# One more look-ahead projection inside the recurrence scan of a four-layer block, with the TensorE wait on hT moved ahead of the first late projection

### Which function is being tuned?

```python
# layer 1, H = 32 heads, S = 8 channels per head, 256 steps
r = (xr @ Wr.T).reshape(B, L, H, S)
k = (xk @ Wk.T).reshape(B, L, H, S)
v = (xv @ Wv.T).reshape(B, L, H, S)
g = silu(xg @ Wg.T)
def step(s, inp):
    k_l, v_l, w_l, r_l = inp
    a = k_l[..., :, None] * v_l[..., None, :]
    out = einsum('bhs,bhst->bht', r_l, faaaa * a + s)
    return a + w_l[..., None] * s, out
_, outs = scan(step, s0, (k, v, w, r))
y = group_norm(outs) * gn_w + gn_b            # groups of 8 channels
x = x + (y * g) @ Wo.T
# then a gated channel mix with fWk, fWr, fWv

# layer 3, both attentions: keys and values of the context, which depend on nothing before
kh = (kv_in @ wk + bk).reshape(b, t, 16, 128)
vh = (kv_in @ wv + bv).reshape(b, t, 16, 128)
```

### What was edited?

A unit is added behind `j` = 7 of the scan, in bank J0, and waits there for the copy of the unit before it; the group behind the scan has one unit less in each round (3 instead of 4 in rounds 0 to 2, 11 instead of 12 in round 3). The total of units stays. ScalarE copies the added unit after it has written hT. TensorE's wait for hT stands ahead of `ahead_late(0)` and `turn_y(1, O1)` instead of behind them. The store queue issues the same stores; its key and query rows of the next layer still go ahead of the store of the third late unit.

```diff
-        IN_SCAN = DIM1 - 1
+        IN_SCAN = 8
...
                         if j == 0:
                             pe.wait_ge(exp_ready, 1)
-                        elif j < IN_SCAN:
+                        else:
                             pe.wait_ge(ahead_copied, u0 + 1 + j)
-                        if j < IN_SCAN:
-                            project_ahead(pe, J0, u0 + 1 + j)
+                        project_ahead(pe, J0, u0 + 1 + j)
                     pe.wait_ge(bonus_ready, 1)
+                    pe.wait_ge(hT_ready, 1)
                     ahead_late(0)
                     turn_y(1, O1)
-                    pe.wait_ge(hT_ready, 1)
...
                         project_fv(2)
                         ahead_late(10)
-                        ahead_late(11)
...
                     front_act(following, act, b_next, S1, None)
+                    copy_ahead(act, J0, u0 + 8)
                     if following == 2:
                         keys2_act(act, J1, 0, 1)
...
                         fetch_fv(2)
                         late(10)
-                        late(11)
```

### What did one profiled run look like?

How to read it: one execution, slowest core, us unless ns; L and a number is a source line. 1 busy time by engine, 2 the same in 40 slices (tenths; PEclk the granted TensorE clock), 3 DMA queues, 4 the chain that set the end, 5 groups by cost and what they waited for, 6 DMA issues and landing times.

```text
span 1311.0 us, 17916 instructions
## 1 busy us (share of the span) xinstructions
PE 1221.0 (93%) x6064; PEld 857.6 (65%) x6064; DVE 792.7 (60%) x2354; ACT 536.6 (41%) x1233; POOL 216.1 (16%) x429
## 2 busy tenths in 40 slices
PE   7788879999999778999999899999999999999998
PEld 4366555465554443444443688888888888888887
DVE  4443427786776247787885566666656666666630
ACT  3243343354444224555455333434343334343432
POOL 3022005242425030102011100000000000000000
PEclk9798889999999779999999999999999999999999
DMA  7444633111111545535424903030303030500000
GB/s 228 143 110 120 195 110 128 73 41 57 57 41 63 157 153 155 182 104 156 144 75 164 331 29 129 1 129 0 129 0 129 0 130 0 193 1 1 1 9 25
DMA packets 100651, 127.58 MB, mean 97 GB/s; under 512 B 6737, under 2 KB 78577, under 8 KB 98321
## 3 DMA queue, kind: packets, MB, share of 16 engines
q1 hardware_dynamic: 99936, 126.14, 29.6%
q10 hardware_dynamic: 624, 0.30, 0.1%
HBM read 79.33 MB, written 46.79 MB: 96 GB/s over the span
## 4 chain that ended last, share of the span: by engine, by line
PE 78%; DMA 8%; DVE 4%; ACT 3%; POOL 2%; issue 2%; SPq 2%; ACTq 0%; POOLq 0%; DVEq 0%
PE J L2452 8%; PE J L2472 8%; PE TT L2460 8%; PE TT L2436 4%; PE S L2426 4%; PE OO L2426 4%; PE OO L1079 4%; PE OO L1076 4%; PE J L324 2%; PE J L1345 2%; PE OO L2693 2%; PE S L636 2%; DMA km<-query_parts 2%; PE J L1079 2%; PE S L1315 2%
## 5 line engine op out<-in xcount | busy, mean ns | idle before, releaser
L2530 ACT ACTIVATE PT<-TT 128x512 f32<-128x512 f32 x128 | 76.4, 597 | 280.2 <-PE TT L2436 280.2
L2565 POOL COPY On<-probs 128x8 f32<-128x8 f32 x128 | 29.0, 227 | 470.2 <-DVE probs L2600 440.9
L2611 DVE TENSOR_SCALAR QK<-J,cols 128x256 f32<-128x256 f32 x126 | 61.0, 484 | 68.6 <-PE J L2452 68.6
L2600 DVE TENSOR_SCALAR probs<-probs,inv 128x257 f32<-128x257 f32 x256 | 79.0, 351 | 4.5
L2436 PE MATMUL TT<-ident,probs 128*128 128x128 f32 x512 | 76.9, 273 | 2.6 <-DVE probs L2600 2.6
L2436 PEld LDWEIGHTS TT<-ident,probs 128*128 128x128 f32 x512 | 63.8, 141 | 16.4 <-DVE probs L2600 3.8
L2606 DVE COPY km<-TT 128x256 f32<-128x256 f32 x128 | 54.1, 423 | 30.8 <-PE TT L2460 30.5
L1076 PE MATMUL OO<-weights_a,ctxT 128*128 128x512 f32 x136 | 66.0, 607 | 6.6 <-ACT weights_a L1090 3.3
L1079 PE MATMUL OO<-ctxT,weights_a 128*128 128x512 f32 x136 | 66.4, 610 | 6.0 <-SPq L308 3.5
L2319 DVE TENSOR_TENSOR_SCAN early<-km,early 128x256 f32<-128x256 f32 x64 | 64.3, 1044 | 10.9 <-ACT early L2090 10.1
L2472 PE MATMUL J<-early,km 128*128 128x256 f32 x256 | 65.8, 379 | 0.3 <-DVE km L2606 0.3
(11 more groups left out here) (414 smaller groups left out, 2707.7 us busy)
## 6 DMA issues: line engine op xcount, KB each, us to landing
wide_keys<-weights_a SPq DMA_DIRECT2D x64, 256.0 KB, 2.1
wide_values<-weights_a SPq DMA_DIRECT2D x56, 256.0 KB, 2.0
query_parts<-weights_a SPq DMA_DIRECT2D x48, 192.0 KB, 2.8
weights_a<-wide_keys SPq DMA_DIRECT2D x16, 512.0 KB, 7.2
weights_a<-wide_values SPq DMA_DIRECT2D x16, 512.0 KB, 8.2
early<-wide_keys SPq DMA_DIRECT2D x16, 512.0 KB, 8.1
early<-wide_values SPq DMA_DIRECT2D x16, 512.0 KB, 9.1
weights_a<-key_parts SPq DMA_DIRECT2D x16, 288.0 KB
```

The lines of the kernel that those rows point to most:

```text
L2530: act.activation(PT[:, n % 2, :], T0[:, :], ACT.Copy).then_inc(pt3_ready, 1)
L2600: ins = dve.tensor_scalar(P_[n % 2][:, qt, :], P_[n % 2][:, qt, :], inv[:, qt, n % 32:n % 32 + 1], None, ALU.mult)
```

### How fast was the old version?

| | |
|---|---|
| median of 3 runs | 1312.77 us (1312.53 to 1315.08) |
| profiled execution, its own time | 1312.77 us |
| span in the profile | 1311.0 us |
| busy over the span: PE, DVE, ACT, POOL | 93%, 60%, 41%, 16% |
| granted TensorE clock, mean | 0.97 |
| start of the unit that opens round 1, 2, 3 (chain of waits) | 250.11, 309.14, 368.45 us |
| first matmul of the next layer's program (timeline) | 466.31 us |
| round 1: ScalarE's write of hT (L413), start and length | 358.41, 1.01 us |

### Faster or slower?

Run time went up by 0.91%.

The changed kernel took 1324.3 us (median of 8 runs, 1319.78 to 1331.43) against 1312.67 us before (8 runs). The ratio is 1.0091, 95% interval 1.0067 to 1.0114, so about 12 us slower; the forecast was 1320.3 us with a range up to 1322.6. The profiled execution of the changed kernel took 1328.43 us, 4 us above that median: in its trace the layer begins 3.1 us later than before (199.27 against 196.20 us), and the part behind the layer is 2.5 us longer, with the same instructions in both places. So the round lengths are compared, not positions in the span.

What follows compares the result with a forecast made beforehand. Each round was taken as bound behind the scan by one serial thread: last sums, transposes, VectorE's group norm. Rounds 0 to 2 gave 6.3 us and round 3 1.3 us, +7.6 us in all: 1320.3 us, range 1317.2 to 1322.6.

Steps and rivals of the forecast that it cites:

- The later transposes: Rounds 0 to 2, behind the scan: a second unit ahead of turn_y moves VectorE's group norm and the meeting 2.1 us later, +6.3 us.
- The unit taken off the tail: End of rounds 0 to 2: the unit taken off ScalarE's tail was not last there; no gain or cost counted.
- What ended last before the meetings: Before the meeting: VectorE ends last at 367.82, 0.25 us after ScalarE's last copy, narrowly.
- the rival named in the prediction: Meetings set by ScalarE's drain and stores; losing a unit gives about 1.5 us in three rounds, near 1308 us; faster 2%.
- Round 3: Keys, queries, group norm and tail start 2.1 us later; the dropped last unit returns 0.8 us, leaving +1.3 us.

### Why was the prediction wrong?

**Direction: right, for one of its two causes.** The forecast was slower with 93%, and the kernel became slower by 0.91%.

**The later transposes: right, and near in size.** The step said that a second unit between the last sums and their transposes moves VectorE's group norm, and with it the end of the round, by 2.1 us in rounds 0 to 2, and that the moved wait for hT costs nothing. VectorE's wait for the transposes grew from 4.69 to 6.68 us (+1.99), round 0 grew by 1.87 us, and hT was written while TensorE was still in the added unit. With only this done to the kernel before (a filler unit ahead of the transposes) it took 1319.2 against 1312.96 us, +0.52%. With the transposes put ahead of the first late unit in the changed kernel, this term was gone (round 0 took 53.94 us, against 53.91 before the change and 55.78 after it), and the kernel took 1315.89 us.

**The unit taken off the tail: wrong, and here the time was missed.** The step said that the unit taken off the end of the round was not last there, and so cost and brought nothing. It was read only as work that may end late. But it was also what kept TensorE busy until the meeting. Without it, and with the meeting later, TensorE idled 4.7 us instead of 1.7, the granted clock fell from 2.4 to 1.2 GHz, and the next round opened at half speed: its first four matmuls took 3.67 to 3.78 us instead of 1.98, and what follows on TensorE was held back too, until the clock came back (between 4 and 5 us after the opening in round 1, about 6 us in round 2). Rounds 1 and 2 grew by 4.13 and 4.87 us, not 2.1. This is shown from both sides. With two useless filler units behind the last late unit of the changed kernel its time fell from 1324.3 to 1317.95 us and the openings took 1.98 us again. With a late unit of the kernel before cut to 16 of 512 columns, so that only TensorE's idle time grew, it rose from 1312.96 to 1317.85 us and the openings took 3.65 to 3.78 us. The Trainium skill, in "TensorE: Matmul & The Clock Gate", section "HAM oscillation — how this bites in real kernels", tells of a kernel whose bursts of matmuls each start at the low clock because TensorE waits for data between them. This case's traces agree, with a meeting of engines in place of the wait for data: granted clock 0.59 and 0.55 in the two stretches of 4 us around an opening that before had 1.00.

**What ended last before the meetings: misread at one of three.** The step said that VectorE ended last, 0.25 us behind ScalarE's last copy. Behind that copy its store was still to be issued, and at the end of round 2 that ended 0.14 us after VectorE (367.96 against 367.82 us); at the ends of rounds 0 and 1 VectorE was last. So the rival named in the prediction, that ScalarE's tail and its store set the meetings, held at one meeting, but losing the unit could bring only those 0.14 us there, since VectorE ended only that much earlier, and not 1.5 us at each of three meetings.

**Round 3: the term was mis-sized.** The step gave +1.3 us: all behind the scan 2.1 us later, 0.8 us back from the dropped last unit. The round went from 97.86 to 97.02 us, -0.84 us, although it too opened slowly: the output projection's transposes came 65.45 us behind its opening instead of 61.76, 3.69 us later. The dropped unit gave back 1.2 us: from the end of GpSimd's last add to the next layer's first matmul it is 0.59 us, where it was 1.77. In the middle of this part TensorE waits for a copy that waits for a store's landing, which takes 9.47 us in the chain of waits before and 8.21 after, 1.3 us less. The next 2.0 us come behind that wait:

```profile
446.41 7.84 PE L1079 MATMUL S<-ctxT,weights_a 128*128 128x512 f32 x12 [4.06 <-ACT weights_a L1092]
```

This is the kernel before, where TensorE comes out of the wait at the low clock. In the changed kernel the wait is shorter and the clock stays up:

```profile
462.67 1.98 PE L1079 MATMUL S<-ctxT,weights_a 128*128 128x512 f32 x4 [3.27 <-ACT weights_a L1092]
464.84 3.70 PE L1079 MATMUL S<-ctxT,weights_a 128*128 128x512 f32 x8 [0.19 <-ACT weights_a L1092]
```

The twelve matmuls take 5.87 us there, from first start to last end, against 7.84 before, and 7.02 to 8.12 us in all five other traces (the kernel before among them). With the idle time of rounds 0 to 2 filled, round 3 of the changed kernel has the same instructions and took 97.84 us, not less than before. So the gain of 0.84 us is that of one execution, and no run shows that it comes again; the +1.3 us shows in neither of the two.

**The sum.** The lengths in the trace make 1.87 + 4.13 + 4.87 - 0.84 = 10.0 us, against 11.9 us by the ratio (8.8 to 15.0). The forecast of 7.6 us had only the transposes' term in it, less what round 3 gives back; the clock's term, which it left at nothing, is 1324.3 - 1317.95 = 6.35 us by the kernel with the idle time filled.

**The main cause, in one sentence:** the change delays the serial end of each round by 2 us and leaves TensorE idle for 4.7 us ahead of the next one, which then opens at 1.2 GHz; the first costs about 0.5% and the second about 0.4 to 0.5%.

### What carries over to other kernels?

When work is moved off the end of a stage, look not only at whether it ended last there, but at how long TensorE now waits before the next matmuls that are on the path; a unit off the critical path can be what keeps the clock. Put independent matmuls behind the last one that a serial tail on another engine needs, and see that they reach up to the meeting; what stands ahead of it delays the meeting. Three units behind the transposes did not do if they ran without a gap: they ended 3.0 us too early, and the openings were slow. In the kernel before, a wait of 1.13 us for a copy held the last one back, and the openings were fast. To tell the two costs apart, fill the idle time with useless matmuls: if the time falls, the clock was being paid for.

### What did the runs show of the hardware?

TensorE's idle time ahead of the three openings, and what the opening unit (four 128x512 float32 matmuls) took: 1.29 us idle, 1.98 us (changed kernel, filled); 1.70 to 1.79 us idle, 1.98 us (kernel before, also with later transposes); 3.01 to 3.10 us idle, 3.62, 3.10 and 2.85 us (transposes first); 3.07 to 3.16 us idle behind a nearly empty unit, 3.65 to 3.78 us (less work); 4.72 to 4.73 us idle, 3.67 to 3.78 us (changed kernel). So between 1.8 and 3.0 us of idle time ahead of a meeting's end lay the difference between a fast and a slow opening, which made a kernel with less matmul work slower and one with more faster. The length of the gap alone does not decide it: in round 3 of the changed kernel four such matmuls took 1.98 us behind a gap of 3.27 us, and in the kernel with less work twelve took 7.02 us behind a gap of 2.94 us. What else decides it no run here tells.
